# Flamingo gated block: the feed-forward's hi and lo parts formed out of PSUM, and their rounding moved to ScalarE

**Profiler page.** How to read it: one execution, slowest core, us unless ns; L and a number is a source line. 1 busy time by engine, 2 the same in 40 slices (tenths; PEclk the granted TensorE clock), 3 DMA queues, 4 the chain that set the end, 5 groups by cost and what they waited for, 6 DMA issues and landing times.

```text
span 310.5 us, 5495 instructions; the slowest of 8 cores (306.2 to 310.5 us)
## 1 busy us (share of the span) xinstructions
PE 262.4 (85%) x1908; PEld 225.3 (73%) x1908; DVE 206.3 (66%) x609; ACT 146.5 (47%) x351; POOL 165.8 (53%) x159
## 2 busy tenths in 40 slices
PE   1869398588779999888987999979999979997996
PEld 0647376466567878677986999867878767986996
DVE  1275845677957676889487845666868688587461
ACT  1125803235729383836642362476666646821220
POOL 1031852454498868685055358079877864034450
PEclk9998959599979999999997999999999999998999
DMA  6989660000000000014010000440000000000101
GB/s 131 206 271 311 216 159 2 0 1 2 1 3 0 11 0 11 1 21 193 11 56 20 2 1 2 123 149 0 12 0 12 0 1 10 10 9 2 36 0 53
DMA packets 9763, 15.89 MB, mean 51 GB/s; under 512 B 1454, under 2 KB 7483, under 8 KB 9736
## 3 DMA queue, kind: packets, MB, share of 16 engines
q1 hardware_dynamic: 9592, 15.40, 17.1%
q0 software_dynamic: 144, 0.13, 0.3%
HBM read 14.35 MB, written 0.66 MB: 48 GB/s over the span
## 4 chain that ended last, share of the span: by engine, by line
PE 31%; DVE 23%; POOL 23%; issue 15%; ACT 4%; DMA 2%; SPq 1%; POOLq 0%; DVEq 0%; ACTq 0%
PE ps L1145 10%; POOL rn L524 7%; POOL w_lo L555 4%; DVE probs L1496 4%; POOL w_hi L552 3%; PE ps L1000 3%; POOL attn_lo_sb L501 3%; PE ps L1017 3%; DVE rot L1452 3%; PE ps L1155 3%; PE ps L1072 3%; DVE rot L1447 2%; PE ps L1090 2%; PE ps L909 2%; DMA xw<-xw 2%
## 5 line engine op out<-in xcount | busy, mean ns | idle before, releaser
L1000 PE MATMUL ps<-attn_hi_sb,xT 128*128 128x512 f32 x128 | 48.0, 424 | 2.4 <-DVE onorm L1519 1.4
L524 POOL TENSOR_TENSOR rn<-ssum,minus_half 128x8 f32<-128x8 f32 x21 | 35.3, 1682 | 26.8 <-DVE ssum L1437 26.4
L1496 DVE CUSTOM_DVE_ANT_0 probs<-ps,mask_sb,rn 128x256 f32<-128x256 f32 x80 | 33.7, 481 | 20.4 <-PE ps L1043 20.4
L593 POOL TENSOR_TENSOR hidl<-hid,hidh 114x256 fp32r<-114x256 f32 (+3 forms) x24 | 21.2, 885 | 45.8 <-DVE hidh L1599 45.8
L755 ACT ACTIVATE probs<-probs,minus_max 128x256 f32<-128x256 f32 x80 | 39.7, 500 | 11.5 <-DVE minus_max L1496 11.2
L1000 PEld LDWEIGHTS ps<-attn_hi_sb,xT 128*128 128x128 f32 x128 | 25.0, 196 | 12.5 <-DVE onorm L1519 4.0
L1145 PE MATMUL ps<-hnTh,w_hi 128*114 128x256 f32 (+3 forms) x96 | 30.8, 321 | 2.1 <-POOL hnTl L578 1.1
L1145 PE MATMUL ps<-hnTl,w_hi 128*114 128x256 f32 (+3 forms) x96 | 29.7, 309 | 0.0
L1145 PE MATMUL ps<-hnTh,w_lo 128*114 128x256 f32 (+3 forms) x96 | 29.6, 309 | 0.0
L805 ACT ACTIVATE gel<-ps,cols 114x256 f32<-114x256 f32 (+3 forms) x24 | 12.7, 528 | 33.3 <-PE ps L1145 28.6
L1017 PE MATMUL ps<-ident,rot 128*128 128x128 f32 x168 | 22.0, 286 | 7.2 <-ACT sq L733 7.0
(11 more groups left out here) (161 smaller groups left out, 680.7 us busy)
## 6 DMA issues: line engine op xcount, KB each, us to landing
attn_w<-wqkv SPq DMA_DIRECT2D x2, 1536.0 KB, 11.4
w_flat<-w SPq DMA_DIRECT2D x2, 1364.0 KB
tab<-tables SPq DMA_DIRECT2D x2, 768.0 KB, 14.2
w_in<-w SPq DMA_DIRECT2D x2, 570.0 KB
xq<-x_seq SPq DMA_DIRECT2D x8, 128.0 KB, 5.8
attn_w<-wo SPq DMA_DIRECT2D x2, 512.0 KB, 10.6
rows<-rows SPq DMA_DIRECT2D x1, 769.0 KB, 10.3
state<-x_own SPq DMA_DIRECT2D x1, 768.0 KB, 15.9
```

Source lines behind the costliest of these rows:

```text
L524: pool.tensor_tensor(rn[:, t % 2, c], ssum[:, n % 2, c], minus_half[:, 0:H], ALU.pow).then_inc(inverted, 1)
L593: pool.tensor_tensor(hidl[0:MW[m], m, 0:width], hid[0:MW[m], m, 0:width], f32(hidh[0:MW[m], m, 0:width]), ALU.subtract).then_inc(hid_lo, 1)
L1000: mm = pe.matmul(bank[:, :], xT[:, a, c, at:at + P], wqkv_s[b][:, c, i * INNER:(i + 1) * INNER], start=(c == n == 0), stop=(c == DC - 1 an ...
L1496: dve.tensor_tensor_reduce(out=probs[:, a, i, :], in0=score_of(a, i), in1=mask, scale=rn[:, t % 2, H + h:H + h + 1], scalar=-MASKED, op0=A ...
```

**Starting point.**

- median of 2 runs: 315.49 us (312.07 and 318.91)
- the profiled execution: 312.28 us
- its span on the slowest core: 310.5 us (cores 306.2 to 310.5)
- PE busy: 262.4 us (85%)
- VectorE busy: 206.3 us (66%)
- POOL busy: 165.8 us (53%)
- ScalarE busy: 146.5 us (47%)
- POOL lo of the gate product, L593: 24 instructions, mean 885 ns
- VectorE gate, L1595: 24 instructions, mean 548 ns

**Task.**

```python
x = x + tanh(g_xattn) * xattn(layernorm(x), ctx)        # x: (4, 1024, 256), ctx: (4, 77, 256)
x = x + tanh(g_ffn) * ffn(layernorm(x))                 # ffn: 2 layers of the following, DIM 256, 8 heads of 64

def _layer(x, wqkv, qs, ksc, wo, lg, lb, w1, b1, w2, b2):
    h = shift_token(x)                                  # second half of the channels one token late
    q, k, v = split(h @ wqkv, 3)
    q = l2norm(q) * qs; k = l2norm(k) * ksc
    q, k = rotary_xpos(q, k)
    o = local_attention(q, k, v)                        # windows of 128, with the one before
    x = x + o @ wo
    h = shift_token(x)
    mu = h.mean(-1, keepdims=True)
    var = h.var(-1, keepdims=True)
    h = (h - mu) / sqrt(var + 1e-05) * lg + lb
    h = h @ w1 + b1                                     # 256 -> 2 * 682
    a, g = split(h, 2, axis=-1)
    h = a * gelu(g)
    return x + h @ w2 + b2                              # 682 -> 256
```

**Patch.** ScalarE rounds the pieces of w1 and w2 in the attention steps; POOL keeps the subtractions, of w1 in steps 3 and 4 in halves, of w2 behind the last step, block by block. The scale and bias of the normalised input are applied by VectorE in PSUM, ScalarE copies the hi part out, and VectorE subtracts from PSUM. The gate product stays in PSUM; ScalarE copies its hi part out, and VectorE subtracts the lo part from PSUM. Waits of TensorE on the gate product become waits on its lo part. The tiles `hnT` and `hid` go.

```diff
             def split_w1(l, piece, pieces):
                 width = DC * 2 * HID // pieces
-                part = slice(piece * width, (piece + 1) * width)
-                pool.wait_ge(d_ffn_w, (l + 1) * 16 * 3)
-                pool.tensor_tensor(w1_hi[:, part], w1_flat[:, part], ones[:, 0:1].to_broadcast((P, width)), ALU.mult)\
-                    .then_inc(w1_rounded, 1)
                 pool.wait_ge(w1_rounded, l * pieces + piece + 1)
-                pool.tensor_tensor(w1_lo[:, part], w1_flat[:, part], f32(w1_hi[:, part]), ALU.subtract)\
-                    .then_inc(w1_split, 1)
-
-            def split_w2(l):
-                parts = ((slice(0, MC), slice(0, NM - 1)), (slice(0, MW[-1]), slice(NM - 1, NM)))
-                for r, m in parts:
-                    width = (m.stop - m.start) * D
-                    pool.tensor_tensor(w2_s[0][r, m, :].rearrange("p m n -> p (m n)"),
-                                       w2_in[r, m, :].rearrange("p m n -> p (m n)"),
-                                       ones[r, 0:1].to_broadcast((r.stop, width)), ALU.mult).then_inc(w2_rounded, 1)
-                for i, (r, m) in enumerate(parts):
-                    pool.wait_ge(w2_rounded, 2 * l + i + 1)
-                    pool.tensor_tensor(w2_s[1][r, m, :], w2_in[r, m, :], f32(w2_s[0][r, m, :]),
+                for at in range(piece * width, (piece + 1) * width, width // 2):
+                    part = slice(at, at + width // 2)
+                    ins = pool.tensor_tensor(w1_lo[:, part], w1_flat[:, part], f32(w1_hi[:, part]), ALU.subtract)
+                ins.then_inc(w1_split, 1)
+
+            def split_w2(l, which):
+
+                for m in which:
+                    rows_in = slice(0, MW[m])
+                    pool.wait_ge(w2_rounded, 2 * l + m // 3 + 1)
+                    pool.tensor_tensor(w2_s[1][rows_in, m, :], w2_in[rows_in, m, :], f32(w2_s[0][rows_in, m, :]),
                                        ALU.subtract).then_inc(w2_split, 1)
 
...
-            def split_hnT(l, g):
-
-                pool.wait_ge(hnT_hi, (l * NG + g) * DC + 1)
-                pool.tensor_tensor(hnTl[:, 0, 0:group_width(g)], hnT[:, 0, 0:group_width(g)],
-                                   f32(hnTh[:, 0, 0:group_width(g)]), ALU.subtract).then_inc(hnT_lo0, 1)
...
-            def split_hid(l, g):
-                width = len(GROUPS[g]) * P
-                for m in range(NM):
-                    pool.wait_ge(hid_hi, (l * NG + g) * NM + m + 1)
-                    pool.tensor_tensor(hidl[0:MW[m], m, 0:width], hid[0:MW[m], m, 0:width],
-                                       f32(hidh[0:MW[m], m, 0:width]), ALU.subtract).then_inc(hid_lo, 1)
 
...
-                    if t in (2, 3):
-                        split_w1(l, 2 * t - 4, W1_PIECES)
-                        split_w1(l, 2 * t - 3, W1_PIECES)
-                    if t == 4:
-                        split_w2(l)
-                split_hnT(l, 0)
+                    if t in (3, 4):
+                        split_w1(l, 2 * t - 6, W1_PIECES)
+                        split_w1(l, 2 * t - 5, W1_PIECES)
+                split_w2(l, range(NM))
                 add_b2(l, 0)
-                split_hid(l, 0)
                 group_rstd(l, 1)
-                split_hnT(l, 1)
                 if l + 1 < LAYERS:
                     split_attn(l + 1, (2,))
-                    split_hid(l, 1)
                     add_b2(l, 1)
                 else:
                     add_b2(l, 1)
-                    split_hid(l, 1)
 
 
...
                 copy_pT(l, t, 1)
+                round_ffn(l, t, 0)
                 square_q(l, t + 1)
+                round_ffn(l, t, 1)
                 if t + 2 < T:
                     copy_hT(l, t + 2)
...
-            def copy_hnT(l, g):
+            def round_w1(l, piece, pieces):
+                width = DC * 2 * HID // pieces
+                part = slice(piece * width, (piece + 1) * width)
+                act.wait_ge(d_ffn_w, (l + 1) * 16 * 3)
+                act.activation(w1_hi[:, part], w1_flat[:, part], ACT.Copy).then_inc(w1_rounded, 1)
+
+            def round_w2(l, half):
+
+                if half == 0:
+                    act.activation(w2_s[0][:, 0:3, :], w2_in[:, 0:3, :], ACT.Copy).then_inc(w2_rounded, 1)
+                else:
+                    act.activation(w2_s[0][:, 3:NM - 1, :], w2_in[:, 3:NM - 1, :], ACT.Copy)
+                    act.activation(w2_s[0][0:MW[-1], NM - 1, :], w2_in[0:MW[-1], NM - 1, :], ACT.Copy).then_inc(w2_rounded, 1)
+
+            def round_ffn(l, t, part):
+
+                if t in (2, 3):
+                    round_w1(l, 2 * t - 4 + part, W1_PIECES)
+                if t == 4:
+                    round_w2(l, part)
+
+            def round_hnT_hi(l, g):
 
                 act.wait_ge(expanded, (l * NG + g) * 2 * NM)
                 for c in range(DC):
-                    act.wait_ge(hnT_ps, (l * NG + g) * DC + (DC if g == 0 else c + 1))
-                    act.activation(hnT[:, c, 0:group_width(g)], hnT_bank(g, c), ACT.Identity,
-                                   bias=col("ln", l * 2 * DC + DC + c), scale=col("ln", l * 2 * DC + c)).then_inc(hnT_ready, 1)
+                    act.wait_ge(hnT_ready, (l * NG + g) * DC + (DC if g == 0 else c + 1))
+                    act.activation(hnTh[:, c, 0:group_width(g)], hnT_bank(g, c), ACT.Copy).then_inc(hnT_hi, 1)
+
+            def round_hid(l, g, m):
+
+                base = l * NG + g
+                act.wait_ge(hid_ready, base * NM + m + 1)
+                act.wait_ge(contracted, q_before(l, GROUPS[g][0]))
+                act.activation(hidh[0:MW[m], m, 0:group_width(g)], hidden_bank(g, m, 1)[0:MW[m]], ACT.Copy).then_inc(hid_hi, 1)
 
...
                 gelu(l, 0, 0)
+                round_hid(l, 0, 0)
                 copy_o(l, T - 1)
                 for m in range(1, NM):
                     gelu(l, 0, m)
+                    round_hid(l, 0, m)
 
                 if l + 1 < LAYERS:
                     round_attn(l + 1)
-                copy_hnT(l, 1)
+                round_hnT_hi(l, 1)
                 for m in range(NM):
                     gelu(l, 1, m)
+                    round_hid(l, 1, m)
                     if l + 1 < LAYERS:
                         if m == 2:
                             copy_hT(l + 1, 1)
...
-                    pe.wait_ge(hid_ready, base * NM + (m - 1 if m else 0))
+                    pe.wait_ge(hid_lo, base * NM + (m - 1 if m else 0))
...
-                pe.wait_ge(hid_ready, l * NG * NM + 1)
+                pe.wait_ge(hid_lo, l * NG * NM + 1)
...
-                pe.wait_ge(w2_split, (l + 1) * 2)
+                pe.wait_ge(w2_split, (l + 1) * NM)
...
-            def round_hnT(l, g):
-                width = len(GROUPS[g]) * P
+            def scale_hnT(l, g):
+                width = group_width(g)
                 for c in range(DC):
-                    dve.wait_ge(hnT_ready, (l * NG + g) * DC + c + 1)
-                    dve.tensor_copy(hnTh[:, c, 0:width], hnT[:, c, 0:width]).then_inc(hnT_hi, 1)
-                dve.wait_ge(hnT_hi, (l * NG + g + 1) * DC)
-                dve.tensor_tensor(hnTl[:, 1, 0:width], hnT[:, 1, 0:width], f32(hnTh[:, 1, 0:width]), ALU.subtract)\
-                   .then_inc(hnT_lo1, 1)
+                    dve.wait_ge(hnT_ps, (l * NG + g) * DC + (DC if g == 0 else c + 1))
+                    dve.tensor_scalar(hnT_bank(g, c), hnT_bank(g, c), col("ln", l * 2 * DC + c), col("ln", l * 2 * DC + DC + c),
+                                      ALU.mult, ALU.add).then_inc(hnT_ready, 1)
+                for c in range(DC):
+                    dve.wait_ge(hnT_hi, (l * NG + g) * DC + (DC if g == 0 else c + 1))
+                    dve.tensor_tensor(hnTl[:, c, 0:width], hnT_bank(g, c), f32(hnTh[:, c, 0:width]), ALU.subtract)\
+                       .then_inc((hnT_lo0, hnT_lo1)[c], 1)
 
             def gate(l, g, m):
 
                 base, width = l * NG + g, group_width(g)
                 dve.wait_ge(gelu_ready, base * NM + m + 1)
                 dve.wait_ge(expanded, base * 2 * NM + 2 * m + 2)
-                dve.wait_ge(contracted, q_before(l, GROUPS[g][0]))
-                dve.scalar_tensor_tensor(out=hid[0:MW[m], m, 0:width], in0=hidden_bank(g, m, 1)[0:MW[m]],
+                dve.scalar_tensor_tensor(out=hidden_bank(g, m, 1)[0:MW[m]], in0=hidden_bank(g, m, 1)[0:MW[m]],
                                          scalar=col("b1", l * 2 * NM + m, parts=MW[m]), in1=gel[0:MW[m], m % 2, 0:width],
                                          op0=ALU.add, op1=ALU.mult).then_inc(hid_ready, 1)
-                dve.wait_ge(hid_ready, base * NM + m + 1)
-                dve.tensor_copy(hidh[0:MW[m], m, 0:width], hid[0:MW[m], m, 0:width]).then_inc(hid_hi, 1)
+                dve.wait_ge(hid_hi, base * NM + m + 1)
+                dve.wait_ge(contracted, q_before(l, GROUPS[g][0]))
+                dve.tensor_tensor(hidl[0:MW[m], m, 0:width], hidden_bank(g, m, 1)[0:MW[m]], f32(hidh[0:MW[m], m, 0:width]),
```

(13 more changed lines are left out.)

**Outcome.** Run time went up by 2.8%.

The changed kernel is slower: the ratio to the kernel before is 1.028 (95% interval 1.021 to 1.035), on about 312 us some 9 us. It lies nearly whole in the profile: the span of the profiled execution is 318.9 us on its slowest core, before 310.5 us. The median over all 11 timed executions is 326.83 us, before 312.78. In some executions of every kernel the cores of one or both dies show a lower granted clock (0.79 to 0.89 for about 0.95) and take longer whatever the change, so the ratio rests on the others, of 320.7 and 322.0 us here, and where few of those were had, stretches of the trace are compared as medians over the eight cores.

A forecast was written before the change was run, and what follows sets the result against it. TensorE was taken to bound the attention steps, and a longer order of dependence the feed-forward. Terms 2.0 + 3.3 + 2.0 - 1.5 gave +5.8 us on the profiled 312.3: predicted 318 us, range 311.5 to 323.5.

The forecast's parts named there:

- layer 0 up to the second group's first gate: Feed-forward, layer 0: later variance counts only in part, +2.0 us, as VectorE's 2.62 us subtraction beside POOL shrinks to about 0.6.
- layer 1: Feed-forward, layer 1: the second group's variance, on which its transposes hang, comes later and all of it counts, +3.3 us.
- the second group's blocks: Feed-forward, second group: a block's chain of about 2.1 us equals TensorE's time, so VectorE's side tasks show, +1.0 per layer.
- returns: Time won back: 1.0 us at the first group's input in layer 0 and 0.5 at the end.
- Attention steps: Attention steps: TensorE is the limit, so moving POOL's rounding of w1 and w2 to ScalarE is worth 0.
- First group's blocks: Feed-forward, first group: gate, copy and subtraction turn serial, about 1.65 us per block for 0.7, variance about 3.3 us later.

**Why the prediction was right in its direction and short in its size.**

The forecast was 318 us, +5.8 us, in a range of 311.5 to 323.5. Measured was a ratio of 1.028 (1.021 to 1.035), about 321 us on 312.3. Direction, range and main cause were right, but the forecast had held a change within 2% likelier (0.50) than a loss of over 2% (0.43), and the sum owes its nearness in part to luck: terms that were too large made up for two that it did not have. The sizes below are stretches between the same instructions of VectorE in two profiles, as medians over the eight cores; they sum to +7.9 us from the first gate of the feed-forward on. Forecast for layer 0 up to the second group's first gate was +2.0, measured +3.4 (1.69 + 2.73 - 1.04); for layer 1 +3.3, measured +2.9 (1.58 + 0.65 + 0.67), of which only 1.58 is what the forecast had in mind; for the second group's blocks +2.0, measured +2.0; for returns -1.5, measured -0.6.

**The main cause of the loss is the gate product.** Formed in PSUM, copied by ScalarE and subtracted by VectorE, each block of the first group makes VectorE wait 0.45 us in its own order for the copy (0.56 us in the second group), and the statistics of the second group stand behind these blocks in that order. With this part of the change alone, the stretches grew by 6.1 us in sum, of 7.9 us in the whole change. Of that, 3.2 us is the first group (from its first gate to the second group's variance 10.98 us before and 12.56 with it, in each layer) and 2.0 us the second group's blocks. With the product put back as before and the rest of the change kept, the stretches grew by 2.9 us only (the ratio, 1.015 with an interval from 1.005 to 1.026, says less). In the first group it is the order that costs: with the gate of the next block issued ahead of the subtraction of the last, the next gelu ahead of the copy, and the last subtraction behind the variance, that stretch was back at 11.09 and 10.98 us with the same instructions. For the second group's 2.0 us no run changed the order, so there the same cause is likely and not shown.

**Attention steps: forecast 0, measured 0.** The forecast read that TensorE is busy 14.20 of 15 us there and that POOL waited for VectorE anyway. From the last gate of layer 0's feed-forward to the first of layer 1's POOL's busy time fell from 56.2 to 45.4 us and ScalarE's rose from 51.2 to 55.8 (core 0), and that stretch went from 86.06 to 86.05 us. ScalarE's added copies fell into its idle time.

**First group's blocks: too large.** The forecast had 1.65 us for a block and the variance 3.3 us later. Measured were 1.30 us and 1.69 (layer 0) and 1.58 us (layer 1). ScalarE's copy of 256 columns takes 0.38 us, not the gelu's 0.47, and the gelu of the next block runs beside the subtraction. The forecast also took about 0.7 us for every block before; one of them, from the gate at 159.39 to that at 160.80 us, had taken 1.41 us already, 0.45 us of it a wait for the gelu, and another pair, with statistics of two tiles between, took 2.33 us before and 2.39 after.

**Second group's blocks: right.** Forecast +1.0 per layer; measured +1.10 and +0.86. The copy of 384 columns took 0.49 us and the subtraction 0.56, for the forecast's 0.58 and 0.6.

**Missed: what POOL does when it is free.** The forecast saw that VectorE's 2.62 us subtraction beside POOL's weight subtraction would shrink once it reads PSUM, and it did (1.14 us for two halves). It lowered layer 0's term from 3.3 to 2.0 for that, where its own figures (2.62 less 0.6) give 1.3. It did not ask where that POOL instruction would go. No longer held back by a part of the input, POOL starts it 0.53 us behind the standard deviations, as soon as ScalarE's copies of the weights are done, and it falls on the normalisation, which TensorE waits for: one instruction of 0.35 us takes 2.40 us, and variance to end of normalisation grows by 2.73 us in layer 0, and by 0.65 in layer 1, where POOL's additions of b2 do the same in small. With that POOL instruction placed behind the additions of b2 the 2.73 fell to 0.65, the stretches summed to 1.9 us less, and the kernel measured a ratio of 1.013 for 1.028. The Trainium skill, in "SBUF — State Buffer", under "SBUF: two separate sides", gives a pair of ports that VectorE and GpSimd share to whichever starts first, for its whole instruction, and has the other one blocked; for VectorE it names instructions in a two-port mode or with two SBUF inputs. This case agrees: the slowed instruction began 0.02 us behind POOL's at 166.27 and ended 0.08 us behind its end (sooner than its own 0.35 us would give, but POOL's ends are rough in a profile), and with POOL's instruction behind the additions of b2 it stood beside VectorE's instructions out of PSUM, which kept their 1.32 and 1.14 us.

**Missed: the clock behind the longer gap.** TensorE waits longer for the normalised input (in layer 0 it is busy 0.30 of the 2 us from 166 us on), and its granted clock is 0.50, the lower level of 1.2 GHz, for about 6.8 us (166.8 to 173.6), where before it was so for about 3.4 us (165.1 to 168.5). In layer 1, 0.67 us more passes from the normalisation to the next gate. With TensorE kept busy through the gap, by extra matmuls whose result is not used, the clock stayed at 1.00 and that stretch fell from 7.06 to 5.91 us. The kernel before pays a part of this too (its clock also falls), so 1.15 us is what the low clock costs in that stretch, not what the change added; what it added stays open.

**Returns: too large.** Forecast were 1.0 us at the first group's input in layer 0 and 0.5 at the end. From the first group's standard deviations to its first gate core 0 gives 20.67 us before and 20.42 after, 0.25 less; the end gave 0.34. The subtractions of w2 now fill POOL from 142.44 to 146.64 us there and push its additions of b2 to 146.61, where they lie beside two SBUF instructions of VectorE, which take 0.72 and 1.01 us for 0.42 and 0.69.

The stretches' sum, 7.9 us less the 0.26 gained ahead of them, lies within the ratio's 6.6 to 11.0 us on 312.

**What to carry to other kernels.**

Moving work off an engine that only waits buys nothing, and moving it into the order of an engine that others wait for costs its waits as well as its busy time; when one engine's instruction depends on another's answer, put the next block's independent instruction between them. When a change frees an engine, follow that engine's next instruction to where it will now run and what it will stand beside, VectorE's SBUF-to-SBUF work above all. Where whole executions scatter by several us, cut the trace at the same instructions on all cores: here most such stretches agreed between cores within 0.1 us, and they showed in which stretch each part of the loss sat.

**What the runs showed of the hardware beyond what was expected.**

- A VectorE tensor_scalar of 128x128 fp32 from SBUF to SBUF, 0.35 us by itself, took 2.37 to 2.53 us in four kernels when a POOL subtraction of 128x1024 ran beside it. Instructions with a PSUM source (two of tensor_scalar within PSUM, 1.32 us, and two subtractions of an SBUF from a PSUM operand, 1.14 us) took as long beside the same POOL instruction as without it.
- VectorE's gate takes as long into PSUM as into SBUF: 0.49 and 0.48 us at 256 columns, 0.62 and 0.61 at 384. The subtraction from PSUM takes 0.42 and 0.56, POOL's between SBUF operands took 0.74 and 1.02.
- TensorE at a granted clock of 0.50 issued the 128x256 products 0.21 us apart, at 1.00 0.12 us. In layer 0, 37 extra matmuls of 128 columns kept the clock at 1.00 through a gap in which it had fallen. The Trainium skill, in "TensorE: Matmul & The Clock Gate", under "What's actually happening", lets the clock depend on how busy the array has been recently; this case agrees, as the clock fell where TensorE was busy 0.30 of 2 us and held at 1.00 where extra matmuls filled those 2 us.
